# Mamba steps: the copies of the turned rows in front of both convolution taps

## What was changed

On TensorE `x_rows(i, 0)` goes in front of `project(i + 1, 0)`, while `x_rows(i, 1)` stays behind it. On ScalarE both copies of the turned rows go in front of `tap(i + 1, 0)`.

```diff
                 for i in range(STEPS):
                     more = i + 1 < STEPS
                     v = xc[:, i % 2]
+                    pe.wait_ge(act_xc, 3 * i + 2)
+                    x_rows(i, 0)
                     if more:
                         project(i + 1, 0)
-                    pe.wait_ge(act_xc, 3 * i + 2)
-                    x_rows(i, 0)
                     x_rows(i, 1)
...
                 for i in range(STEPS):
                     more = i + 1 < STEPS
-                    if more:
-                        tap(i + 1, 0)
                     for c in range(2):
                         act.wait_ge(pe_xt, 2 * i + c + 1)
                         if i:
                             act.wait_ge(pool_xd, 2 * (i - 1) + c + 1)
                         nc.scalar.copy(xtok[:, c], work[c][:, :]).then_inc(act_xt, 1)
                     if more:
+                        tap(i + 1, 0)
                         tap(i + 1, 1)
```

## The computation

```python
x_in = hidden_states @ Wx
B_in = hidden_states @ WB
C_in = hidden_states @ WC
xBC = jnp.concatenate([x_in, B_in, C_in], axis=-1)
xp = jnp.pad(xBC, ((0, 0), (K - 1, 0), (0, 0)))
for k in range(K):                       # K = 4 taps
    acc = acc + xp[:, k:k + S, :] * conv_w[:, k]
xBC = silu(acc)
...
state = dA_t[..., None, None] * state + dt_t[..., None, None] * x_t[..., None] * B_t[:, :, None, :]
y = jnp.einsum('bhdn,bhn->bhd', state, C_t)
...
g = (y + D * x) * silu(gate)
normed = g * lax.rsqrt(var + EPS) * norm_w
return normed @ Wout
```

## Baseline

| | value |
|---|---|
| time, median of 3 (lowest to highest) | 1194.95 us (1193.68 to 1203.29) |
| the profiled execution: time / span | 1195.19 us / 1193.4 us |
| TensorE matmul busy, whole span | 1035.7 us (87%) |
| VectorE busy, whole span | 765.1 us (64%) |
| ScalarE busy, whole span | 662.5 us (56%) |
| from 370 to 470 us (Mamba steps): PE / VectorE / ScalarE / GpSimd busy | 96.70 / 73.38 / 72.54 / 41.80 us |
| granted TensorE clock there | 1.00 |

### One profiled run, no edit

The page is one execution under the profiler, slowest core; times in us unless marked ns, Lnnn a source line. Parts: engine busy times, 40 slices in busy tenths (PEclk is TensorE's granted clock), DMA queues, the critical chain, the costliest instruction groups (busy, mean ns, idle before and its releaser), DMA issues. The chain is left out here.

```text
span 1193.4 us, 18997 instructions
## 1 busy us (share of the span) xinstructions
PE 1035.7 (87%) x6837; PEld 858.4 (72%) x6837; DVE 765.1 (64%) x1695; ACT 662.5 (56%) x1212; POOL 349.0 (29%) x305
## 2 busy tenths in 40 slices
PE   4689999999999999999999838693288996999997
PEld 2377888878878788787888626583286885788885
DVE  5776767768686767667686574011667995555555
ACT  4257777686867777777767533131357785322221
POOL 5015245353454353533634430403400000000002
PEclk9789999999999999999999969897597997999999
DMA  6221002001020020200000081272300003300001
GB/s 248 89 87 40 14 4 68 4 24 48 6 66 6 6 65 7 65 7 3 24 4 6 1 216 25 97 225 71 119 1 1 1 2 104 100 1 1 1 1 36
DMA packets 55776, 56.45 MB, mean 47 GB/s; under 512 B 5364, under 2 KB 49112, under 8 KB 55683
## 3 DMA queue, kind: packets, MB, share of 16 engines
q1 hardware_dynamic: 54147, 51.17, 14.2%
q0 software_dynamic: 1536, 4.07, 1.1%
HBM read 46.92 MB, written 8.43 MB: 46 GB/s over the span
## 5 line engine op out<-in xcount | busy, mean ns | idle before, releaser
L206 PE MATMUL bank<-hT_hi,halves 128*128 128x256 f32 (+3 forms) x820 | 272.4, 332 | 21.3 <-DVEq L896 8.8
L891 DVE SCALAR_TENSOR_TENSOR arena<-bank,arena 128x255 f32<-128x255 f32 (+2 forms) x576 | 232.7, 474 | 74.4 <-ACT arena L757 74.4
L208 PE MATMUL bank<-hT_hi,halves 128*128 128x256 f32 (+3 forms) x820 | 253.1, 309 | 0.0
L207 PE MATMUL bank<-hT_lo,halves 128*128 128x256 f32 (+3 forms) x820 | 252.9, 308 | 0.0
L206 PEld LDWEIGHTS bank<-hT_hi,halves 128*128 128x128 f32 (+2 forms) x820 | 153.9, 188 | 45.8 <-issue 17.0
L777 ACT ACTIVATE bank<-bank 128x512 f32<-128x512 f32 x192 | 108.5, 582 | 106.7 <-PE bank L642 106.2
L207 PEld LDWEIGHTS bank<-hT_lo,halves 128*128 128x128 f32 (+2 forms) x820 | 154.2, 188 | 11.1 <-issue 1.7
L208 PEld LDWEIGHTS bank<-hT_hi,halves 128*128 128x128 f32 (+2 forms) x820 | 153.9, 188 | 11.0 <-issue 2.5
L905 DVE TENSOR_TENSOR arena<-bank,arena 128x512 f32<-128x512 f32 x192 | 126.5, 687 | 23.7 <-ACT bank L777 16.3
L757 ACT ACTIVATE arena<-bank,arena 128x256 f32<-128x256 f32 x192 | 98.2, 564 | 61.0 <-PE bank L208 61.0
L671 PE MATMUL bank<-arena 128*128 128x256 f32 x512 | 121.3, 380 | 6.4 <-POOL arena L849 6.4
(11 more groups left out here) (280 smaller groups left out, 1844.7 us busy)
## 6 DMA issues: line engine op xcount, KB each, us to landing
arena<-in_L_attn_Wx SPq DMA_DIRECT2D x8, 512.0 KB, 3.4
arena<-in_L_attn_Wz SPq DMA_DIRECT2D x8, 512.0 KB, 5.4
arena<-in_L_attn_Wout SPq DMA_DIRECT2D x8, 512.0 KB, 4.0
arena<-in_L_wmod SPq DMA_DIRECT2D x2, 1536.0 KB, 10.1
arena<-in_L_ffn_w_gate SPq DMA_DIRECT2D x8, 352.0 KB
arena<-in_L_ffn_w_up SPq DMA_DIRECT2D x8, 352.0 KB
arena<-in_L_ffn_w_down SPq DMA_DIRECT2D x8, 352.0 KB
x_slots<-y_acc SPq DMA_DIRECT2D x2, 1024.0 KB, 6.5
```

The source lines that it names most:

```text
L206: nc.tensor.matmul(out, left[0], right[0], start=first, stop=False)
L207: nc.tensor.matmul(out, left[0], right[1], start=False, stop=False)
L208: return nc.tensor.matmul(out, left[1], right[0], start=False, stop=last)
L891: nc.vector.scalar_tensor_tensor(out=acc[:, p_, m % 2, sh:], in0=pair_of(i, p_)[:, (m % 2) * S:(m % 2 + 1) * S - sh], scalar=conv_w[:, ct, ...
```

## A guess before measuring

The prediction took a Mamba step as bounded by TensorE, with almost no slack towards VectorE. 24 steps by 1.0 us and 7 by 0.65 us gave 28.5 us, taken as 27: 1222 us, 1206 to 1230 us in 8 of 10 cases.

## Timing with the edit

Change in run time: +2.8%.

The changed kernel took 1230.34 us (median of 4 runs, 1227.28 to 1234.09) against 1196.21 us of the kernel before beside it (1193.68 to 1203.29). The ratio is 1.0278, 95% interval [1.0248, 1.0308].

The account below looks back on a forecast made before the run.

Parts of the forecast that it names:

- The second copy can't start before the rows behind the projection are turned: ScalarE, Mamba step: second copy runs from about 422.3 to 422.8, so the tap starts at 422.8, not 421.39, 1.4 us later.
- 0.45 us of waiting for the exponential: VectorE, ahead of the masked tiles: this slack takes part of the delay; they start at about 426.95, not 425.93, 1.0 us later.
- TensorE then waits for the second convolution: It follows the masked tiles at once; TensorE waits 1.0 us longer for it, in a few steps only 0.65 us.
- 24 steps by 1.0 us and 7 by 0.65 us: Sum of the growth of the Mamba steps: 28.5 us, taken as 27 as some may be absorbed.
- In the 8 steps where TensorE waits for the copies nothing is gained: Earlier copies let decay products start earlier there, 8.2 us in all, but masked tiles still wait for VectorE: nothing counted back.
- The forecast's way to the other side: The 8.2 us come back in full and VectorE's idle time ahead of its convolution (1.78 us) hides the later tap: 1187 us.

## Afterwards

### Why the prediction was right, and where it was short

The main cause of the 2.8% is that ScalarE starts the next step's first convolution tap 1.3 us later in each of the Mamba steps, behind two copies of which the second waits for rows that TensorE turns only after the projection. With ScalarE's reordering alone the kernel took 1233.91 us (ratio 1.0306), with TensorE's alone 1195.77 us (0.9996), and the whole change 1230.34 us (1.0278).

- *The second copy can't start before the rows behind the projection are turned, so the tap starts 1.4 us later.* Right: it was 1.3 us later (1.67 us instead of 0.35 us after the one-column activation behind ScalarE's table load). One reading beside it is wrong: in the kernel before, what starts behind the rows, at 422.31 us, is the first of the two copies, and not the second. The sum doesn't use this. With both halves turned ahead of the projection the tap started 0.5 us sooner and the ratio fell to 1.0168.
- *0.45 us of waiting for the exponential takes part of it, and the masked tiles start 1.0 us later.* Right: they started 0.9 us later. With only TensorE's order changed the tap was 0.4 us late and the masked tiles were not late at all; from that tap on (0.75 us), over the orders that were run, each 0.1 us of the tap was 0.1 us of the step.
- *TensorE then waits for the second convolution.* The place is only partly right. It waits one product earlier, ahead of the third decay product, for the first masked tile: 30.8 us instead of 6.2 us. The wait for the convolution's end went from 8.8 to 10.6 us only, as the first wait had delayed all that stands ahead of it.
- *24 steps by 1.0 us and 7 by 0.65 us.* Somewhat too high for the ordinary steps: the 23 of them grew by 0.85 us in the mean, 19.6 us in all (six by 0.73 to 0.76 us, the others by 0.83 to 0.91 us).
- *In the 8 steps where TensorE waits for the copies nothing is gained, and they get 1.0 us longer like the others.* Right that nothing is gained, but here the sum was too small. What TensorE waited for the copies, 8.2 us in all, did fall to 1.8 us and came back as a later wait, of 2.21 or 2.22 us, in the 7 steps behind the casts of weights. In 5 of the 7 the granted clock was then 0.50, 1.2 GHz, for about 3.4 us, and these five cost 2.0 us and not 1.0 us; the two that kept the full clock cost 1.0 us, as forecast. With a block of 8 matmuls done twice in that wait (1.7 us more of matmuls, 0.48 us of wait left), all 7 ran at the full clock and were 1.0 us shorter than those five, with more work.

The Trainium skill (TensorE: Matmul & The Clock Gate, Part 1, What's actually happening) says that "the default state is throttled, and activity releases the throttle". The trace agrees: the half clock came behind the idle stretch, and went away when this was filled. That two of the seven steps with the same 2.21 us wait kept the full clock shows that the fall isn't certain.

The forecast was 1222 us, in a range of 1206 to 1230 us. By the ratio the changed kernel takes 1194.95 x 1.0278 = 1228.2 us, inside the range; its own median, 1230.34 us, lies 0.3 us above it. In the steps 31.5 us were lost where 27 us were forecast; the 5 falls of the clock, 1.0 us each, are more than that difference, and the ordinary steps were a little cheaper than forecast: two misses that partly cancel. The forecast had nothing for the code outside of these steps, which gave 4.1 us of the 35.6 us. The forecast's way to the other side, the waits for the copies coming back in full and the tap hidden in VectorE's idle time ahead of its convolution, failed at its second half: that idle time isn't slack, as VectorE waits there for the tap itself.

Settled only in part: the 6.7 us by which the profiled run was longer behind the Mamba steps. It went with TensorE's clock there: in one stretch of 50 us the granted clock was 0.83 and not 0.94, and the same 2573 matmuls behind the steps were busy for 428.5 us and not 418.7 us. In the profiled run with the tap between the copies, a kernel with a ratio of only 1.0025, that part took 531.8 us with 429.1 us busy, and with the matmuls done twice 524.5 us with 421.1 us, so it doesn't go with the lengths of the steps. Why the clock was lower in these two runs no run here shows. The part ahead of the steps was 2.6 us shorter with a granted clock of 0.92 against 0.85, and it was so again with the matmuls done twice, but not in the other kernels, of which two have ScalarE's whole reordering too; why stays open.

### What to carry to other kernels

Before an instruction is moved up in an in-order engine, ask for each one it passes whose idle time that one ends. Here ScalarE had a quarter of its time free in these steps (72.54 us busy of 100), yet its first tap is a link between TensorE and VectorE with 0.4 us of slack, and a copy that waits for something late holds it up. One copy in the engine's own gap ahead of the tap was free in the ordinary steps; a second one behind a late producer was not.

An earlier release is worth nothing when the next wait of the same engine ends no sooner: the 0.98 us gained in front of the decay products was waited for again 3 us later. Two short waits that join can cost more than their sum: 0.98 and 0.34 us became one of 2.21 us, and in five steps of seven the half clock cost 1.0 us on top.

### What the runs showed of the hardware beyond this

With one and the same wait of TensorE, 2.21 or 2.22 us, the granted clock fell to half in five steps of seven and not in two, within one run. So the same step has two lengths, 21.57 and 22.57 us. Two other orders have the wait in the same seven steps (2.20 to 2.22 us): with only ScalarE's part of the change the clock fell in six of seven, and with both halves of the rows turned ahead of the projection in two of seven. Where the waits of these steps were shorter it fell in none: in the kernel before, with 0.98 and 0.34 us a few us apart (1.88 and 0.34 us in the first of the seven), all took 20.6 us, and with 8 matmuls done twice, which left 0.48 us of the wait, all took 21.57 us. That is one profiled run for each kernel.
